# One tile in four of the first normalization on ScalarE, between the modulation and the second normalization

## The chip, the cores and the metric

The kernel runs on one core of a Trainium2 chip. The metric is the device time of one execution in microseconds; the time before is the median of three runs. The engines are named as the profile names them: PE (TensorE), PEld (its weight loads), DVE (VectorE), ACT (ScalarE), POOL (GpSimd), SP (SyncE).

## The reference

One layer: a modulated layer norm, a gated linear recurrence, a second modulated layer norm and a mixture of 8 experts of which each token takes the best two. x is 32 x 256 tokens of 128 values, f32.

```python
mod = (_silu(c) @ wmod).reshape(32, 6, 1, -1)
sa, ca, ga, sb, cb, gb = (mod[:, i] for i in range(6))      # ga, gb clamped away from 0
h = _layernorm(x) * (1 + ca) + sa
g, a, v = sigmoid(h @ Wg.T + bg), sigmoid(h @ Wd.T + bd), h @ Wv.T + bv
x = x + ga * (scan(h_t = a_t * h_{t-1} + (1 - a_t) * v_t) * g)
h = _layernorm(x) * (1 + cb) + sb
probs = softmax(h @ gate_w.T + gate_b); top 2 of 8
x = x + gb * sum over the two of prob * (relu(h @ w1 + b1) @ w2 + b2)
```

## The kernel before, in words

The 8192 tokens are 64 tiles of 128, in 16 groups of four tiles (`NG = 16`, `GT = 4`); a group is two sequences. The program is written out by hand, one instruction stream for each engine, each in order, with semaphores between them. It has two stages.

The first stage goes through the groups. For group g: DVE takes the statistics of x (`stats1`, line 845) and their variances (`variances`, line 856); the scales `rstd` and `nmr` are finished in batches of groups, by DVE itself for the batches in `QUICK` (the first two are group 0 and groups 1 to 3, lines 884 to 893, announced by `quick_scales`), by POOL for the others (`scales`, lines 537 to 553, announced by `slow_scales`). `normalize` (line 905) makes `xn` = x * rstd + nmr, one instruction for each of the four tiles. PE transposes (`turn_xn`, line 1296), ACT applies the modulation (`modulate`, line 630, gives `hT`), PE projects three times (`project`, line 1322), ACT makes `a`, `vs` and `tg` (`gates`, lines 638 to 646), DVE makes `u`, scans and gates (`scan`, lines 915 to 923, gives `r`), PE transposes `r` (`turn_r`, line 1328), DVE adds x (`residual`, line 928) and takes the second statistics (`stats2`, line 851). Three turns later the second norm follows: ACT `normalize2` (line 653), PE `turn_xn2`, ACT `modulate2` (line 662), PE `logits` and `turn_back`, ACT `payload` (line 669) and `copy_gb` (line 675, on which PE's next `turn_r` waits), besides a part of the weights in half precision (`w_high`, line 687) and `exps` (line 682). DVE chooses the experts (`choose`) and computes each token's row (`place_rows`, which ends in `idx`, line 1057), each as a chain of small steps laid between the larger instructions (`along`). POOL then scatters each token's row to memory, sorted by pair of experts (`scatter`, line 562), in the turns that `SCATTER_IN` names. SP loads the weights as `residual` gets done.

The second stage, from about 216 us on, is a loop over sorted tiles of 256 tokens: two expert layers on PE (lines 1449 to 1468), ReLU on ACT (line 748), the split in halves and the sum on DVE, and an indirect write on POOL (line 586).

The order around the change is that of ACT's stream. Ahead of its loop stand `modulate(0)`, `gates(0)`, `modulate(1)`. In each turn it runs `gates(turn + 1)`, `modulate2`, `modulate(turn + 2)`, `normalize2`, `payload`, `copy_gb`, `w_high`, `exps`. DVE has `normalize(0)` and `normalize(1)` ahead of its loop; group 2 is normalized after the scan of group 0 and group 3 after its residual, group 4 at the end of turn 1, and group g + 3 between the scan and the residual of g from turn 2 on. `XN_ACT` is the number of a group's tiles that ACT normalizes: with 0, ACT's own `normalize` (lines 615 to 623) is not called, and PE waits for `xn_ready` alone.

Of the kernel before, what the change touches and what calls it, by code (L numbers as in the profile page):

```python
# [35 lines left out]
NG = NT // GT  # L36
# [23 lines left out]

NORM2_IN = [()] * 2 + [(g,) for g in range(NG - 5)] + [(NG - 5, NG - 4), (NG - 3,), ()]
MOD2_IN = [()] * 3 + [(g,) for g in range(NG - 5)] + [(NG - 5, NG - 4), (NG - 3,)]
XN_ACT = 0
WP = 512
PAIRS = E * (E - 1) // 2
TW = 2 * P
# [21 lines left out]
def adaln_moe_kernel(nc, x, Wg, bg, Wv, bv, Wd, bd, gate_w, gate_b, w1, b1, w2, b2, c, wmod, out):  # L88
# [6 lines left out]
    with ExitStack() as ctx:  # L95
# [216 lines left out]
        def xrow(t):  # L312
            return xs[:, t, :]
# [4 lines left out]
        def after(eng, signal, count):  # L318

            if not (isinstance(count, int) and count <= 0):  # L320
                eng.wait_ge(signal, count)
# [4 lines left out]
        def batch_cols(x, n):  # L326

            _, first, second = BATCHES[n]
            if not second:
                return x[:, first[0] * GT:(first[-1] + 1) * GT]  # L330
            if not first:
                return x[:, NT + second[0] * GT:NT + (second[-1] + 1) * GT]
            return batch_pairs(x[:, first[0] * GT:first[0] * GT + 2 * (NT - AHEAD * GT)])
# [7 lines left out]
        def batch_part(x, n):  # L341
            _, first, second = BATCHES[n]
            x = x[:, 0:(len(first) + len(second)) * GT]
            return x.rearrange("p (b t) -> p b t", b=2) if first and second else x
# [8 lines left out]
        def scaled1(eng, g):  # L353
            scaled(eng, [g in first for _, first, _ in BATCHES].index(True))
# [246 lines left out]
        def _(act):  # L601
# [13 lines left out]
            def normalize(g):  # L615

                after(act, xnT_ready, g - 1)
                scaled1(act, g)
                for j in range(GT - XN_ACT, GT):
                    t = g * GT + j  # L620
                    ins = act.activation(xn[g % 2][:, j * P:(j + 1) * P], xrow(t), ACT.Identity,
                                         bias=nmr[:, t:t + 1], scale=rstd[:, t:t + 1])
                ins.then_inc(xna_ready, 1)

            def modulate(g):
                act.wait_ge(xnT_ready, g + 1)
                after(act, z_ready, 3 * (g - 1))
                for b in range(GB):
                    bb = g * GB + b
                    ins = act.activation(hT[g % 2][:, b * S:(b + 1) * S], bank[0][:, b * S:(b + 1) * S],  # L630
                                         ACT.Identity, bias=sa[:, bb:bb + 1], scale=ca1[:, bb:bb + 1])
                ins.then_inc(hT_ready, 1)

            def gates(g):
                k = g % 2
                act.wait_ge(z_ready, 3 * g + 1)
                after(act, r_ready, g - 1)
                act.activation(a[k][:, :], bank[2][:, :], ACT.Sigmoid, bias=bcol[:, 1:2]).then_inc(z_used, 1)
                act.wait_ge(z_ready, 3 * g + 2)
                for b in range(GB):  # L640
                    bb = g * GB + b
                    ins = act.activation(vs[k][:, b * S:(b + 1) * S], bank[3][:, b * S:(b + 1) * S], ACT.Identity,
                                         bias=gabv[:, bb:bb + 1], scale=gaN[:, bb:bb + 1])
                ins.then_inc(z_used, 1)
                act.wait_ge(z_ready, 3 * g + 3)
                act.activation(tg[k][:, :], bank[1][:, :], ACT.Sigmoid, bias=bcol[:, 0:1]).then_inc(z_used, 1)

            def normalize2(g):
                scaled2(act, g)
                after(act, xn2T_ready, g - 1)  # L650
                for j in range(GT):
                    t = g * GT + j
                    ins = act.activation(xn2[g % 2][:, j * P:(j + 1) * P], x1row(t), ACT.Identity,
                                         bias=nmr[:, NT + t:NT + t + 1], scale=rstd[:, NT + t:NT + t + 1])
                ins.then_inc(xn2_ready, 1)

            def modulate2(g):
                act.wait_ge(xn2T_ready, g + 1)
                after(act, back_ready, g if g < OTHER[0] else g - 1)
                for b in range(GB):  # L660
                    bb = g * GB + b
                    ins = act.activation(h2_tile(g)[:, b * S:(b + 1) * S], h2_bank(g)[:, b * S:(b + 1) * S],
                                         ACT.Identity, bias=sbc[:, bb:bb + 1], scale=cb1[:, bb:bb + 1])
                ins.then_inc(h2T_ready, 1)

            def payload(g):
                act.wait_ge(back_ready, g + 1)
                after(act, scattered[slot(g)], uses(g) * (16 * GT))
                act.activation(pay[:, tiles(g), 0:D], h2_bank(g)[:, :].rearrange("p (t d) -> p t d", t=GT), ACT.Copy
                               ).then_inc(h2_ready, 1)  # L670

            def copy_gb(g):
                act.wait_ge(gb_ready, g + 1)
                after(act, scattered[slot(g)], uses(g) * (16 * GT))
                act.activation(pay[:, tiles(g), GB0:GB0 + D].rearrange("p (b u) d -> p b u d", b=GB),
                               bank[4][:, 0:GB * D].rearrange("p (b d) -> p b d", b=GB).unsqueeze(2).to_broadcast(
                                   [P, GB, GT // GB, D]), ACT.Copy).then_inc(gb_copied, 1)

            def exps(sg):
                n = SGS[sg] * GT  # L680
                act.wait_ge(d_ready, sg + 1)
                act.activation(Ex[:, 0:n, :], L[:, 0:n, :], ACT.Sigmoid).then_inc(e_ready, 1)

            def w_high(n, arrived, f, hi, done):

                act.wait_ge(arrived[n // 2], 16)
                act.activation(hi[:, n * WP:(n + 1) * WP], f[:, n * WP:(n + 1) * WP], ACT.Copy).then_inc(done, 1)

            NP = E * H // WP
            if XN_ACT:  # L690
                for g in range(2):
                    normalize(g)
            act.wait_ge(setup_dve, DVE_MODA)
            modulate(0)
            if XN_ACT:
                normalize(2)
# [2 lines left out]
            modulate(1)  # L699
            act.wait_ge(setup_dve, DVE_MODB)  # L700
            for turn in range(NG):
                if XN_ACT and turn + 3 < NG:
                    normalize(turn + 3)
                if turn + 1 < NG:
                    gates(turn + 1)
                for g in MOD2_IN[turn]:
                    modulate2(g)
                if turn + 2 < NG:
                    modulate(turn + 2)
                for g in NORM2_IN[turn]:  # L710
                    normalize2(g)
                if turn == NG - 1:
                    normalize2(NG - 2)
                for g in MOD2_IN[turn]:
                    payload(g)
                if turn == NG - 1:
                    modulate2(NG - 2)
                copy_gb(turn)
                if turn == NG - 1:
                    payload(NG - 2)  # L720
                if 3 <= turn < 3 + NP:
                    w_high(turn - 3, w2_in, w2f, w2hi, w2_hi)
                if NG - NP <= turn:
                    w_high(turn - (NG - NP), w1_in, w1f, w1hi, w1_hi)
                if turn in CHOOSE_IN:
                    exps(CHOOSE_IN[turn])
# [53 lines left out]
        def _(dve):  # L780
# [116 lines left out]
            def normalize(g):  # L897

                if XN_ACT == GT:
                    return  # L900
                after(dve, xnT_ready, g - 1)
                scaled1(dve, g)
                for j in range(GT - XN_ACT):
                    t = g * GT + j
# [620 lines left out]
```

## Time and profile before

| | us |
|---|---|
| median of three runs | 525.93 |
| the runs | 524.76, 528.93, 525.93 |
| the profiled execution, its time | 528.29 |
| the profiled execution, its span | 526.5 |
| PE busy in the span | 419.7 (80%) |
| DVE busy | 444.2 (84%) |
| ACT busy | 298.6 (57%) |
| POOL busy | 219.1 (42%) |

The busy times are of the whole span, which has stages with different limits; the rows below take them apart. A timeline row gives the start, the time taken, the engine, the line and the tiles (output<-inputs); in square brackets stands how long the engine had been idle before it and what ended that. Rows of several instructions are merged (x4): the starts of consecutive rows then give the time that each one adds to its engine's stream, as instructions overlap a little.

### The profile page before, as it was taken

Reading aid. Unit: us, or ns where it says so; the run is one execution under the profiler, and the core shown is the slowest. Engines: PE = TensorE matmul, PEld = TensorE weight load, DVE = VectorE, ACT = ScalarE, POOL = GpSimd, SP = SyncE. Lnnn points to the kernel's source line nnn. Section 1 sums busy time; section 2 is a strip of 40 time slices with the busy share of each in tenths; the row PEclk is TensorE's granted clock in tenths of the full one; section 3 lists DMA queues with packets and bytes.
Section 4 is the critical chain, followed back from the end, with each engine's and each line's share of the span. In section 5 each row is a group of like instructions: output and inputs, shape, how many; then the busy total and the mean of one; then the engine's idle time right before and its main releaser. Section 6 shows DMA issues by size and latency. Waiting matters only on the chain.

```text
span 526.5 us, 14959 instructions
## 1 busy us (share of the span) xinstructions
PE 419.7 (80%) x4292; PEld 344.0 (65%) x4293; DVE 444.2 (84%) x1275; ACT 298.6 (57%) x757; POOL 219.1 (42%) x325
## 2 busy tenths in 40 slices
PE   3857898867867540699999999999999899989950
PEld 2424555644545540489898888988888788888850
DVE  5889899857668674899999999999999989998960
ACT  1547896767754510267665676656666555556530
POOL 7053233757776566013344333344333333333331
PEclk9989888988776555599999999999999999999995
DMA  8535343523312234313333322223322322222210
GB/s 241 151 101 168 92 169 111 198 95 123 119 64 106 105 124 151 81 53 82 83 84 107 97 75 80 77 75 94 84 74 78 75 72 66 71 72 72 66 39 0
DMA packets 48139, 51.04 MB, mean 97 GB/s; under 512 B 5455, under 2 KB 41760, under 8 KB 48083
## 3 DMA queue, kind: packets, MB, share of 16 engines
q1 hardware_dynamic: 39968, 33.17, 22.8%
q0 software_dynamic: 7040, 16.93, 8.9%
q8 instruction: 30, 0.49, 0.4%
q10 hardware_dynamic: 1074, 0.23, 0.2%
q14 instruction: 27, 0.21, 0.1%
HBM read 27.43 MB, written 24.70 MB: 99 GB/s over the span
## 4 chain that ended last, share of the span: by engine, by line
PE 38%; issue 19%; DVE 19%; POOL 9%; ACT 8%; another core or an unknown queue 2%; DMA 1%; SPq 1%; POOLq 0%; DVEq 0%; ACTq 0%
POOL sorted_rows L562 6%; ACT xs L748 5%; PE bank L1468 5%; PE bank L1466 5%; PE bank L1465 5%; PE bank L1449 4%; PE bank L1451 4%; PE bank L1450 4%; PE bank L1435 3%; DVE xs L1230 2%; PE bank L1461 2%; PE bank L1322 2%; DVE xn L905 2%; DVE hT L1243 2%
## 5 line engine op out<-in xcount | busy, mean ns | idle before, releaser
L586 POOL DMA_INDIRECT out_dram<-tg,midx x92 | 106.0, 1152 | 202.2 <-DVE tg L1251 188.2
L748 ACT ACTIVATE xs<-bank,bcols 128x256 f32<-128x256 f32 x368 | 139.7, 499 | 16.4 <-PE bank L1451 16.0
L1466 PE MATMUL bank<-w2hi,w2f 128*128 x736 | 122.0, 219 | 0.0
L1465 PE MATMUL bank<-w2hi,xs 128*128 x736 | 121.7, 219 | 0.0
L1232 DVE TENSOR_TENSOR w2f<-xs 128x1024 f16<-128x1024 f32 x92 | 112.7, 1225 | 3.2
L1449 PE MATMUL bank<-xh,w1hi 128*128 128x256 f16 x368 | 101.6, 276 | 0.1
L1451 PE MATMUL bank<-xh,w1lo 128*128 128x256 f16 x368 | 101.5, 276 | 0.0
L1450 PE MATMUL bank<-xl,w1hi 128*128 128x256 f16 x368 | 101.5, 276 | 0.0
L1468 PE MATMUL bank<-w2lo,xs 128*128 x736 | 101.1, 219 | 0.0
L758 ACT ACTIVATE xn<-bank,xs 128x128 f32<-128x128 f32 x92 | 28.8, 364 | 98.8 <-issue 60.5
L562 POOL DMA_INDIRECT sorted_rows<-pay,idx x64 | 65.2, 1018 | 33.3 <-issue 18.1
L1466 PEld LDWEIGHTS bank<-w2hi,w2f 128*128 128x128 f16 x736 | 72.0, 98 | 0.3
L1465 PEld LDWEIGHTS bank<-w2hi,xs 128*128 128x128 f16 x736 | 71.6, 98 | 0.2
L1230 DVE CAST xs<-xs 128x1024 f16<-128x1024 f32 x92 | 65.0, 707 | 2.4 <-ACT xs L748 2.0
L1322 PE MATMUL bank<-hT,wT 128*128 128x512 f32 x96 | 60.4, 749 | 2.6 <-ACT hT L630 2.6
L1468 PEld LDWEIGHTS bank<-w2lo,xs 128*128 128x128 f16 x736 | 56.4, 98 | 0.1
L1449 PEld LDWEIGHTS bank<-xh,w1hi 128*128 x368 | 36.4, 99 | 6.3 <-issue 1.7
L1451 PEld LDWEIGHTS bank<-xh,w1lo 128*128 x368 | 36.4, 99 | 4.7
L1450 PEld LDWEIGHTS bank<-xl,w1hi 128*128 x368 | 36.5, 99 | 4.3
L1461 PE MATMUL bank<-b2row,ones 128*128 x184 | 25.6, 221 | 8.6 <-DVE hT L1243 4.9
L1243 DVE SCALAR_TENSOR_TENSOR hT<-bank,xs,xn 128x128 f32<-128x128 f32 x92 | 27.9, 345 | 4.1 <-ACT xn L758 3.6
L1435 PE MATMUL bank<-ident,xs 128*128 128x128 f32 x94 | 19.4, 290 | 13.9 <-issue 8.1
(233 smaller groups left out, 707.6 us busy)
## 6 DMA issues: line engine op xcount, KB each, us to landing
xs<-sorted_rows SPq DMA_DIRECT2D x46, 260.0 KB
xs<-sorted_rows SPq DMA_DIRECT2D x47, 128.0 KB, 2.4
sorted_rows<-padt SPq DMA_DIRECT2D x10, 582.0 KB
w2f<-in_L_ffn_w_dram SPq DMA_DIRECT2D x4, 512.0 KB, 3.7
xs<-in_L_ffn_w_dram SPq DMA_DIRECT2D x4, 512.0 KB, 4.1
xs<-in_L_attn_x_dram SPq DMA_DIRECT2D x3, 512.0 KB, 8.6
out_dram<-tg,midx POOLq DMA_INDIRECT x92
sorted_rows<-pay,idx POOLq DMA_INDIRECT x64
```

Of the source, the lines that this page charges most:

```text
L562: pool.indirect_dma_start(sorted_rows, bass.IndirectOffsetOnAxis(idx[:, t:t + 1], 0), pay[:, slot(g) * GT + j, :], None).then_inc(scattere ...
L586: pool.indirect_dma_start(out_rows, bass.IndirectOffsetOnAxis(midx[k][:, t:t + 1], 0), yout[k][:, t, :], None, bounds_check=TOK - 1, oob_i ...
L748: ins = act.activation(hf[e][:, cc, :], bank[2 * e + cc // 2][:, (cc % 2) * TW:(cc % 2 + 1) * TW], ACT.Relu, bias=bcols[n % 2][:, e * HC + ...
L1230: dve.tensor_copy(hh[n % 2][e][:, :, :], hf[e][:, :, :]).then_inc(hh_ready, 1)
L1232: dve.tensor_tensor(hl[n % 2][e][:, :, :], hf[e][:, :, :], hh[n % 2][e][:, :, :], ALU.subtract).then_inc(hl_ready, 1)
L1322: pe.matmul(bank[1 + i][:, :], wT[:, i, :], hT[g % 2][:, :], start=True, stop=True).then_inc(z_ready, 1)
L1449: pe.matmul(o, whi, xh[n % 2][:, :], start=True, stop=False)
L1450: pe.matmul(o, whi, xl[n % 2][:, :], start=False, stop=False)
L1451: ins = pe.matmul(o, wlo, xh[n % 2][:, :], start=False, stop=True)
L1465: pe.matmul(o[t], hh[n % 2][e][:, cc, t * P:(t + 1) * P], whi, start=False, stop=False)
L1466: pe.matmul(o[t], hl[n % 2][e][:, cc, t * P:(t + 1) * P], whi, start=False, stop=False)
L1468: ins = pe.matmul(o[t], hh[n % 2][e][:, cc, t * P:(t + 1) * P], wlo, start=False, stop=(cc == HC - 1))
```

## The change

`XN_ACT` goes from 0 to 1, and in ACT's loop the call of `normalize(turn + 3)` goes from the head of the turn to the place between `modulate(turn + 2)` and `normalize2`.

```diff
-XN_ACT = 0
+XN_ACT = 1
@@ ACT's loop
             for turn in range(NG):
-                if XN_ACT and turn + 3 < NG:
-                    normalize(turn + 3)
                 if turn + 1 < NG:
                     gates(turn + 1)
                 for g in MOD2_IN[turn]:
                     modulate2(g)
                 if turn + 2 < NG:
                     modulate(turn + 2)
+                if XN_ACT and turn + 3 < NG:
+                    normalize(turn + 3)
                 for g in NORM2_IN[turn]:
                     normalize2(g)
```

With `XN_ACT = 1` these lines, unchanged, take effect as well. ACT's function, its calls ahead of the loop, DVE's count of tiles and PE's second wait:

```python
        def normalize(g):                                    # ACT
            after(act, xnT_ready, g - 1)
            scaled1(act, g)
            for j in range(GT - XN_ACT, GT):
                t = g * GT + j
                ins = act.activation(xn[g % 2][:, j * P:(j + 1) * P], xrow(t), ACT.Identity,
                                     bias=nmr[:, t:t + 1], scale=rstd[:, t:t + 1])
            ins.then_inc(xna_ready, 1)
...
        if XN_ACT:
            for g in range(2):
                normalize(g)
        act.wait_ge(setup_dve, DVE_MODA)
        modulate(0)
        if XN_ACT:
            normalize(2)
...
            for j in range(GT - XN_ACT):                     # DVE
...
            if XN_ACT:                                       # PE, turn_xn
                pe.wait_ge(xna_ready, g + 1)
```

## Rows read from the trace of the kernel before

**Rows 1.** Stretches: us, then PE, PEld, DVE, ACT, POOL busy (instructions), PEclk, DMA share, GB/s

```profile
18.60:92.00 73.40, 58.08 (x274) 34.75 (x271) 68.62 (x242) 53.12 (x112) 24.07 (x70) 0.91 0.37 120
92.00:160.00 68.00, 51.12 (x272) 33.86 (x272) 49.24 (x215) 47.84 (x104) 47.61 (x88) 0.85 0.32 117
160.00:216.00 56.00, 23.97 (x136) 19.52 (x135) 37.62 (x194) 14.02 (x32) 31.85 (x32) 0.51 0.32 119
216.00:526.00 310.00, 277.09 (x3588) 249.80 (x3588) 276.67 (x557) 179.28 (x506) 105.99 (x92) 0.97 0.28 74
```

**Rows 2.** Chain that ended last, start-up: start us, us, what

```profile
13.83 3.73 PE bank L1322 x4
...
17.58 1.03 ACT vs L642 x2
...
18.64 0.70 DVE u L915
```

**Rows 3.** Timeline of POOL

```profile
85.85 0.59 POOL L543 TENSOR_TENSOR newton<-rstd 128x16 f32<-128x16 f32 x1 [12.71 <-DVE rstd L874]
...
92.33 1.33 POOL L562 DMA_INDIRECT sorted_rows<-pay,idx  x1 [0.65 <-issue]
...
116.95 1.27 POOL L562 DMA_INDIRECT sorted_rows<-pay,idx  x1 [4.29 <-DVE idx L1057]
```

**Rows 4.** Timeline of ACT, start-up

```profile
12.25 1.02 ACT L630 ACTIVATE hT<-bank,sa,ca 128x256 f32<-128x256 f32 x2 [8.39 <-PE bank L1296]
...
15.93 0.69 ACT L638 ACTIVATE a<-bank,bcol 128x512 f32<-128x512 f32 x1 [2.67 <-PE bank L1322]
```

**Rows 5.** Timeline of DVE, start-up

```profile
16.49 0.17 DVE L893 SCALAR_TENSOR_TENSOR nmr<-total,rstd 128x12 f32<-128x12 f32 x1
...
18.64 0.69 DVE L915 SCALAR_TENSOR_TENSOR u<-a,vs 128x512 f32<-128x512 f32 x1 [0.63 <-ACT vs L642]
```

**Rows 6.** Timeline of DVE, groups 3 to 5

```profile
46.06 1.11 DVE L905 TENSOR_SCALAR xn<-xs,rstd,nmr 128x128 f32<-128x128 f32 x4
47.08 0.69 DVE L928 TENSOR_TENSOR pay<-bank,xs 128x512 f32<-128x512 f32 x1
...
55.66 0.69 DVE L928 TENSOR_TENSOR pay<-bank,xs 128x512 f32<-128x512 f32 x1 [1.62 <-PE bank L1328]
...
63.56 0.68 DVE L928 TENSOR_TENSOR pay<-bank,xs 128x512 f32<-128x512 f32 x1
```

**Rows 7.** Timeline of ACT, turns 3 and 6

```profile
50.13 1.65 ACT L653 ACTIVATE xn<-pay,nmr,rstd 128x128 f32<-128x128 f32 x4
51.67 0.60 ACT L669 ACTIVATE pay<-bank 128x512 f32<-128x512 f32 x1
...
71.31 0.69 ACT L646 ACTIVATE tg<-bank,bcol 128x512 f32<-128x512 f32 x1
```

**Rows 8.** Timeline of PE

```profile
13.76 4.85 PE L1322 MATMUL bank<-hT,wT 128*128 128x512 f32 x6
...
32.03 1.12 PE L1328 MATMUL bank<-ident,r 128*128 128x128 f32 x4 [4.78 <-DVE r L923]
...
36.55 1.98 PE L1322 MATMUL bank<-hT,wT 128*128 128x512 f32 x4 [0.53 <-ACT hT L630]
...
62.67 0.66 PE L1328 MATMUL bank<-ident,r 128*128 128x128 f32 x4 [0.40 <-DVE r L923]
```

**Rows 9.** Groups of ACT's instructions, 40 to 92 us: busy, mean ns | idle before, releaser

```profile
L642 ACT ACTIVATE vs<-bank,gabv,gaN 128x256 f32<-128x256 f32 x12 | 6.2, 574 | 2.3 <-PE bank L1322 2.3
...
L646 ACT ACTIVATE tg<-bank,bcol 128x512 f32<-128x512 f32 x7 | 4.8, 688 | 7.9 <-PE bank L1322 7.8
```

**Rows 10.** Timeline of ACT, scatters' stretch

```profile
105.04 0.60 ACT L669 ACTIVATE pay<-bank 128x512 f32<-128x512 f32 x1 [3.08 <-remote]
...
109.33 0.60 ACT L675 ACTIVATE pay<-bank 128x512 f32<-128x512 f32 x1 [3.69 <-remote]
...
172.64 1.02 ACT L662 ACTIVATE h2T<-bank,sbc,cb 128x256 f32<-128x256 f32 x2 [6.33 <-remote]
```

## The prediction

> **What bounds the kernel now.** I read the stretches first, then the chain that ended last, then the single engines' timelines around each stage. The table of stretches [rows 1] splits the 526.5 us into parts with different limits. From 18.6 to 92 us VectorE (DVE) is busy 68.62 of 73.4 us, ScalarE (ACT) 53.12: this is the part in which DVE sets the pace, and the diff takes work from DVE. From 92 to 160 us DVE is busy only 49.24 of 68 us and GpSimd (POOL) 47.61; from 160 to 216 us no engine is full. From 216 us on the experts' loop runs for 310 us, and none of the changed lines is in it. So at most the first 216 us can move by themselves, and the rest is shifted as a block.
>
> The chain that ended last [rows 2] shows how the first 19 us hang together: the first projection on TensorE (PE, line 1322), then ACT's `vs` (line 642), then DVE's first scan input `u` (line 915). Behind 92 us the pace is handed to POOL [rows 3]: it waits 12.71 us for DVE's seed of the variances (85.85), makes the scales, then issues scatters one after another from 92.33, and pauses again for 4.29 us until DVE's `idx` (116.95). A delay or a gain on DVE before 85.6 therefore moves POOL's whole run of scatters, and with it the tail and the loop.
>
> **The change, part by part.** The diff reads as a move of one call, but it also sets `XN_ACT` from 0 to 1. That switches on three more places: DVE's `normalize` makes three tiles in place of four, PE's `turn_xn` waits for `xna_ready` as well as `xn_ready`, and ACT gets `normalize(0)` and `normalize(1)` ahead of `modulate(0)` and `normalize(2)` ahead of `gates(0)`. In all 16 tiles of 128x128 move, no DMA.
>
> *Start-up, the largest term.* ACT's queue is in order. `normalize(1)` waits for the scales of the batch of groups 1 to 3, and `modulate(0)` now stands behind it. Before, `modulate(0)` ran at 12.25 us and `gates(0)` followed at 15.93 [rows 4]. The scales of that batch end with the `nmr` step at 16.49 + 0.17 = 16.66 us [rows 5]. DVE gets there one tile sooner, as group 0 has three tiles: one tile is 0.255 us (four take 46.06 to 47.08, 1.02 us [rows 6]). So 16.40. The ACT tile costs 0.385 us of queue: the trace has no such instruction on xs, the nearest row is `normalize2`, the same form, of which four take 50.13 to 51.67 = 1.54 us [rows 7]. `modulate(0)` then starts at 16.8, takes its 1.02 us [rows 4], and project(0) starts at about 17.9 instead of 13.76 [rows 8]: +4.1 us. Queued behind it are all of project(0), `turn_xn(1)`, `gates(0)` and, through `vs`, the scan of group 0 on DVE, which had waited just 0.63 us [rows 5]; nothing covers the delay, as DVE's next instruction is that scan. `normalize(2)` on ACT (0.385) lies under project(0), whose first four matmuls take 3.73 us [rows 2].
> Bounds of this term: 3.6 us if the ACT tile costs nothing in front of `modulate(0)` and PE takes up at once; 6.0 us if PE is still slow when project(1) comes. PE would now idle for some 4 us ahead of project(0), from 13.76 to 17.9. After a comparable idle of 4.78 us its four transposes took 1.12 us, where 0.66 is usual [rows 8], and four projections took 3.73 us early [rows 2] against 1.98 later [rows 8]. Project(0) was slow before too, so I take no extra, and up to 1.75 us for project(1).
>
> *DVE's tiles in the DVE-bound part.* Group 1's tile saves nothing, as DVE then waits for the scan anyway. Groups 2 to 11 are normalized on DVE between 18.6 and 92 us: 10 x 0.255 = 2.6 us at most. But behind the tiles stands `residual`, which waits for the transposes of `r`, and the tiles are its cover. In group 4 it waited 1.62 us (55.66), so there nothing is won; in group 5 the transposes run 62.67 to 63.33 and `residual` starts at 63.56, so 0.23 is left [rows 6, 8]. In the turns with `choose` or `place_rows` each removed tile leaves a dependent small step without a partner, which gives back about a third. I take 1.6 us; bounds 0.5 (if most turns behave as that of group 4) and 2.6.
>
> *After 92 us* four more tiles go (groups 12 to 15), but DVE is not full there. One or two lie ahead of an `idx` that POOL waits for [rows 3]: 0.3 us saved, bounds 0 and 0.7.
>
> *ACT's added work.* 13 tiles in the turns, 0.385 each, stand between `modulate` and `normalize2`. Delayed by them are `normalize2`, `payload`, `copy_gb`, the weights' halves and the next `gates`. From 40 to 92 us ACT waited 7.9 us ahead of `tg` and 2.3 us ahead of `vs`, almost all for PE [rows 9], seven turns of about 1.4 us: that hides 0.385 in most turns. Without that cover (at 71.31 `tg` follows its predecessor without a wait [rows 7]) a turn costs up to 0.385 on PE's logits and the next `turn_r`. I take 0.2 in all; bounds 0 and 13 x 0.385 = 5.0, of which a third at most seems open, 1.7. The waits that the new calls carry (scales, and `xn` free again) are met by then: the scales of groups 8 and later are made two turns ahead, those of groups 4 to 7 one or two. PE's wait on `xna_ready` comes a turn or more after ACT's tile.
> What the row says of engines: a tile costs 0.385 on ACT against 0.255 on DVE [rows 6, 7]. The Trainium skill, "ScalarE: Activation LUTs", Rules for kernel authors, advises adds and multiplies on VectorE rather than ScalarE. By that rule the move is a loss of 0.13 us for each of 16 tiles, 2.1 us, and the time would be 528.3 + 2.1 = 530.4; by the rows it is a loss only where ACT is on the path, so the sum leaves it out, and rival A is that rule's case.
>
> *Sum*: +4.1 - 1.6 - 0.3 + 0.2 = +2.4 us. The profiled execution took 528.29 us (span 526.5), 0.45% over the median 525.93 of the runs shown; 528.29 + 2.4 = 530.7, scaled to the median 528.3 us.
>
> **Rivals.**
> *A. ACT or a slow PE takes over* (the sum with its upper bounds). For it: ACT's tile is the dearer one, ACT has turns without waits, and PE gets a longer idle early. Against it: ACT waits over 10 us from 40 to 92 us [rows 9]. Start-up +6.0, ACT +1.7, savings 1.0: +6.7 us, 532.6.
> *B. Faster: late results on ACT are no longer met.* In the scatters' stretch ACT stands still 3.08 us (105.04) and 3.69 us (109.33) and once 6.33 us (172.64) on releases for which the profile shows no cause ("remote") [rows 10]. If these stalls belong to something with a time of its own (the scatters' transfers), a schedule shifted by 2.4 us can miss one. The price of the last is 6.3 us on the tail; the change turns faster once more than 2.4 us of it is gone: 528.3 - 6.3 = 522.0. Against it: the stalls came with the scatters, which shift too.
> *C. The start-up delay is covered*, and only savings are left: -1.6 - 0.3 = -1.9 us, 524.0. For it: POOL has idle time ahead of its first scales [rows 3]. Against it: that idle ends with DVE's seed, which stands behind the delayed scan.
> *D. The change does nothing to the path*: all tiles hidden on both sides, 525.9. Against it: the order of ACT's queue at start-up is plain in the code.
>
> **How the numbers follow.** Forecast 0.62 (+0.5 to +4.5 us: 526.4 to 530.4), A 0.18, B 0.08, C with D 0.12. The likeliest case gives 528.3. The range takes in C and most of A: 523.5 to 533.0, leaving out the far ends of A and B. About 1% is what a measurement of this kernel can tell from no change, 5.3 us: slower by that needs A (0.12 of its 0.18 lies above 531.2), faster needs nearly all of B and of C's savings (0.04). So same 0.84.
>
> **What would show it.** Right: ACT's first `hT` at about 16.8 us, DVE's first `u` at about 22.7, with 5 us of idle ahead of it in place of 0.63; three DVE tiles of 0.255 in each group and 16 ACT tiles on xs; POOL's first scatter at about 92.33 + 4.1 - 1.6 + 0.2 = 95.0; the loop's first matmuls some 2 us later, its length unchanged. Wrong: `u` of group 0 within 2 us of 18.6; DVE still as full, with more waits ahead of line 928 than now (then the savings were cover); ACT without waits ahead of `tg` in most turns (A); a stall on ACT near 172 us that is gone or doubled (B).

## The result, and the profile after

| | before | after |
|---|---|---|
| median, us | 525.40 | 530.78 |
| runs (number), us | 519.86 to 528.93 (10) | 527.85 to 532.15 (10) |
| ratio to before, 95% interval | | 1.0117 [1.0081, 1.0154] |
| the profiled execution, its time | 528.29 | 529.82 |
| the profiled execution, its span | 526.5 | 528.0 |

The change costs time: 5.4 us between the medians, 4.3 to 8.1 us by the interval (525.4 x 0.0081 and x 0.0154). The ratio is not the quotient of the two medians (1.0102 here); in the runs below the two differ by up to 0.003, and what follows goes by the ratio and its interval. The two profiled executions differ by only 1.5 us: that of the kernel before was a slow one, 2.9 us above its median, and that of the changed kernel lay 1.0 us below its own. So one pair of traces can't tell what the change costs. The changed kernel was timed twice more, each time beside the kernel before: 1.0081 [1.0047, 1.0115] and 1.0086 [1.0050, 1.0122].

The stretches of the changed kernel, shifted by the delay so that they answer to [rows 1] (same columns):

```profile
22.70:95.00 72.30, 55.32 (x274) 33.74 (x273) 66.59 (x232) 56.40 (x121) 24.18 (x70) 0.95 0.39 121
95.00:163.00 68.00, 54.95 (x275) 34.91 (x275) 49.22 (x214) 51.42 (x112) 47.11 (x88) 0.82 0.32 116
163.00:218.00 55.00, 23.15 (x130) 19.23 (x130) 37.12 (x191) 12.09 (x27) 32.00 (x32) 0.50 0.33 121
218.00:528.00 310.00, 278.01 (x3588) 250.99 (x3588) 276.47 (x557) 180.22 (x506) 106.03 (x92) 0.97 0.28 74
```

The DVE-bound part, from the first `u` to the first scatter, now runs from 23.30 to 95.40 us, 72.1 us where it took 73.7 (18.64 to 92.33), with 2.0 us less DVE work (66.59 for 68.62) and 3.3 us more ACT work (56.40 for 53.12). The loop's load is that of before. That leaves the first 23 us for the loss, which the experiments below put to the test. ACT's timeline there, which answers to [rows 4]:

```profile
10.41 0.49 ACT L621 ACTIVATE xn<-xs,nmr,rstd 128x128 f32<-128x128 f32 x1 [6.55 <-DVE nmr L893]
17.00 0.49 ACT L621 ACTIVATE xn<-xs,nmr,rstd 128x128 f32<-128x128 f32 x1 [6.09 <-DVE nmr L893]
17.40 1.00 ACT L630 ACTIVATE hT<-bank,sa,ca 128x256 f32<-128x256 f32 x2
18.30 0.48 ACT L621 ACTIVATE xn<-xs,nmr,rstd 128x128 f32<-128x128 f32 x1
20.69 0.69 ACT L638 ACTIVATE a<-bank,bcol 128x512 f32<-128x512 f32 x1 [1.91 <-PE bank L1322]
```

Line 621 is the new tile. The second one is `normalize(1)`: ACT stands still for 6.09 us until DVE's `nmr`, and the first `hT`, which needs the transposes that PE ends at 11.32 + 1.12 = 12.44 (first row below), starts right behind the tile at 17.40. In the trace before it started at 12.25. PE and DVE hand the wait on; PE's timeline [rows 8], then DVE's [rows 5, 6]:

```profile
11.32 1.12 PE L1296 MATMUL bank<-ident,xn 128*128 128x128 f32 x4 [3.93 <-DVE xn L905]
...
18.54 4.52 PE L1322 MATMUL bank<-hT,wT 128*128 128x512 f32 x6 [4.41 <-ACT hT L630]
...
24.81 1.98 PE L1322 MATMUL bank<-hT,wT 128*128 128x512 f32 x4 [1.09 <-ACT hT L630]
```

```profile
16.79 0.17 DVE L893 SCALAR_TENSOR_TENSOR nmr<-total,rstd 128x12 f32<-128x12 f32 x1
17.00 0.86 DVE L905 TENSOR_SCALAR xn<-xs,rstd,nmr 128x128 f32<-128x128 f32 x3
...
23.30 0.69 DVE L915 SCALAR_TENSOR_TENSOR u<-a,vs 128x512 f32<-128x512 f32 x1 [5.25 <-ACT vs L642]
...
49.81 0.86 DVE L905 TENSOR_SCALAR xn<-xs,rstd,nmr 128x128 f32<-128x128 f32 x3
50.64 0.69 DVE L928 TENSOR_TENSOR pay<-bank,xs 128x512 f32<-128x512 f32 x1
...
59.13 0.69 DVE L928 TENSOR_TENSOR pay<-bank,xs 128x512 f32<-128x512 f32 x1 [1.80 <-PE bank L1328]
```

DVE's wait ahead of the first `u` is 5.25 us in place of 0.63. Group 4's `residual` still waits, 1.80 us for 1.62. POOL's timeline, which answers to [rows 3], has the same gaps as before (12.50 for 12.71, 4.15 for 4.29), only later:

```profile
88.84 0.22 POOL L543 TENSOR_TENSOR newton<-rstd 128x16 f32<-128x16 f32 x1 [12.50 <-DVE rstd L874]
...
95.40 1.22 POOL L562 DMA_INDIRECT sorted_rows<-pay,idx  x1 [0.65 <-issue]
...
120.44 1.27 POOL L562 DMA_INDIRECT sorted_rows<-pay,idx  x1 [4.15 <-DVE idx L1057]
```

ACT's groups from 40 to 92 us [rows 9] show its waits shrink, `vs` 0.5 us for 2.3 and `tg` 4.3 for 7.9, while the new tile lies there without a wait of its own:

```profile
L642 ACT ACTIVATE vs<-bank,gabv,gaN 128x256 f32<-128x256 f32 x14 | 7.3, 585 | 0.5 <-PE bank L1322 0.5
L646 ACT ACTIVATE tg<-bank,bcol 128x512 f32<-128x512 f32 x6 | 4.2, 694 | 4.3 <-PE bank L1322 4.2
L621 ACT ACTIVATE xn<-xs,nmr,rstd 128x128 f32<-128x128 f32 x7 | 3.6, 512 | 0.0
```

The late releases in the scatters' stretch [rows 10] are still there, in ACT's timeline at 110.06, 112.93 and 175.17:

```profile
110.06 0.60 ACT L669 ACTIVATE pay<-bank 128x512 f32<-128x512 f32 x1 [3.54 <-remote]
...
112.93 0.60 ACT L675 ACTIVATE pay<-bank 128x512 f32<-128x512 f32 x1 [2.28 <-remote]
...
175.17 1.02 ACT L662 ACTIVATE h2T<-bank,sbc,cb 128x256 f32<-128x256 f32 x2 [6.35 <-remote]
```

### The profile page after: what moved, and what is told of

Read it like the earlier page. It is cut to its first block, busy times and chain, and to the rows that moved or that the text cites. A ratio compares the mean times of both kernels' runs of the same rounds, so it can differ in the third digit from the quotient of the medians.

```text
span 528.0 us, 14974 instructions
## 1 busy us (share of the span) xinstructions
PE 420.3 (80%) x4292; PEld 344.7 (65%) x4293; DVE 441.0 (84%) x1259; ACT 305.1 (58%) x773; POOL 218.9 (41%) x325
## 4 chain that ended last, share of the span: by engine, by line
PE 39%; issue 20%; DVE 16%; POOL 10%; ACT 8%; another core or an unknown queue 2%; DMA 1%; SPq 1%; POOLq 0%; DVEq 0%; ACTq 0%
POOL sorted_rows L562 6%; ACT xs L748 6%; PE bank L1466 5%; PE bank L1468 5%; PE bank L1465 5%; PE bank L1449 5%; PE bank L1450 4%; PE bank L1451 4%; PE bank L1435 2%; PE bank L1461 2%; DVE xs L1230 2%; PE bank L1355 2%; DVE st L845 1%; PE bank L1322 1%
## 5 line engine op out<-in xcount | busy, mean ns | idle before, releaser
L748 ACT ACTIVATE xs<-bank,bcols 128x256 f32<-128x256 f32 x368 | 139.7, 499 | 16.8 <-PE bank L1451 16.5
L1465 PEld LDWEIGHTS bank<-w2hi,xs 128*128 128x128 f16 x736 | 72.1, 98 | 0.1
L1322 PEld LDWEIGHTS bank<-hT,wT 128*128 128x128 f32 x96 | 19.4, 231 | 21.3 <-issue 12.2
```

The lines of the kernel that those rows point to most:

```text
L748: ins = act.activation(hf[e][:, cc, :], bank[2 * e + cc // 2][:, (cc % 2) * TW:(cc % 2 + 1) * TW], ACT.Relu, bias=bcols[n % 2][:, e * HC + ...
L1322: pe.matmul(bank[1 + i][:, :], wT[:, i, :], hT[g % 2][:, :], start=True, stop=True).then_inc(z_ready, 1)
L1465: pe.matmul(o[t], hh[n % 2][e][:, cc, t * P:(t + 1) * P], whi, start=False, stop=False)
```

## The experiments

The theory after the result: the loss is the start-up wait behind `normalize(1)`, and the tiles taken from DVE in the turns give back a little. Rivals: the new place of the call in the turn costs time; ACT's added work costs time; the late releases moved. Each ratio is to the kernel before, timed beside it on the same chip. Its medians there were 526.54 us for the first four kernels below, 526.73 for the next four, 523.27 beside the kernel before itself, and 525.93 for the last three: so the chips differ by up to 3.5 us.

**The wait alone.** The kernel before, with no tile moved; `modulate(0)` only waits for the scales of groups 1 to 3.

```diff
             act.wait_ge(setup_dve, DVE_MODA)
+            scaled1(act, 1)
             modulate(0)
```

> The kernel before, with one wait added: ACT's modulate(0) waits for the scales of groups 1 to 3, no tile moves. Theory S (the start-up wait is the loss, the removed DVE tiles give part of it back): project(0) about 4.6 us later, nothing given back, so the time +4 to +5 us (about 530). Rival A (ACT's 13 tiles in the turns are the loss): +0 to +1 us, as no ACT work is added. Rival N (the late releases in the scatters' stretch have a time of their own and take up a shift): +0 to +2 us.

Measured: 530.66 us, ratio 1.0110 [1.0066, 1.0153], as much as the whole change. ACT's timeline and DVE's show the same delay with no tile on ACT at all:

```profile
17.33 1.02 ACT L630 ACTIVATE hT<-bank,sa,ca 128x256 f32<-128x256 f32 x2 [13.47 <-DVE nmr L894]
...
23.34 0.69 DVE L916 SCALAR_TENSOR_TENSOR u<-a,vs 128x512 f32<-128x512 f32 x1 [4.75 <-ACT vs L642]
```

**The turns alone, the start alone.** The changed kernel with ACT's tile only in groups 3 to 15 (`XNG` stands for `XN_ACT` in the loops and waits), then only in groups 0 to 2.

```diff
+XNG = [int(g >= 3) for g in range(NG)]      # the second kernel: int(g < 3)
...
-                for j in range(GT - XN_ACT):
+                for j in range(GT - XNG[g]):
...
-                if XN_ACT:
-                    pe.wait_ge(xna_ready, g + 1)
+                if XNG[g]:
+                    pe.wait_ge(xna_ready, sum(n > 0 for n in XNG[:g + 1]))
```

> The change without its start-up part: ACT makes the fourth tile of groups 3 to 15 only, groups 0 to 2 are normalized on DVE alone. Theory S: no delay of modulate(0), the DVE tiles of groups 3 to 15 are saved, so -1.5 to -2.5 us against the kernel before (about 523). Rival A: as the changed kernel or slower, +3 to +6 us. Rival N: within 1 us of before.

> The other half alone: ACT makes the fourth tile of groups 0 to 2 only, DVE all tiles of the others. Theory S: the delay of modulate(0) of 4.6 us, of which group 2's tile gives back 0.2: +4 to +5 us, no less than the changed kernel less 0.5 us. Rival A: +0 to +1 us. Rival N: +0 to +2 us.

Measured: the turns alone 525.02 us, 0.9988 [0.9956, 1.0019]; the start alone 530.44 us, 1.0080 [1.0045, 1.0115]. So the loss is the start's. The gain of the turns, 0.6 us by the ratio, is less than the 1.5 to 2.5 that were expected, and too small for the runs to tell from nothing.

**`normalize(1)` behind `modulate(0)`.** The changed kernel, all 16 tiles on ACT, with the set-up order `normalize(0)`, `modulate(0)`, `normalize(1)`, `gates(0)`, `modulate(1)`, `normalize(2)`.

```diff
-                for g in range(2):
-                    normalize(g)
+                normalize(0)
             act.wait_ge(setup_dve, DVE_MODA)
             modulate(0)
             if XN_ACT:
-                normalize(2)
+                normalize(1)
             act.wait_ge(setup_dve, DVE_GATES)
             gates(0)
             modulate(1)
+            if XN_ACT:
+                normalize(2)
```

> The changed kernel with its set-up calls put in another order: ACT runs normalize(0), modulate(0), normalize(1), gates(0), modulate(1), normalize(2); all 16 tiles stay on ACT. Theory S: normalize(1) now waits where ACT waits for the first projection anyway, so the start-up delay falls from 4.6 us to under 0.5 and the time is 1 to 2.5 us under that of the kernel before (about 523 to 524). Rival A: still +3 to +5 us. Rival N: within 1 us of before.

Measured: 524.62 us, 0.9980 [0.9951, 1.0009]. ACT's timeline: the wait for `nmr` is still 3.43 us, but it stands behind `hT` and under PE's first projection.

```profile
10.64 0.49 ACT L621 ACTIVATE xn<-xs,nmr,rstd 128x128 f32<-128x128 f32 x1 [6.78 <-DVE nmr L894]
12.77 1.02 ACT L630 ACTIVATE hT<-bank,sa,ca 128x256 f32<-128x256 f32 x2 [1.64 <-PE bank L1297]
17.22 0.50 ACT L621 ACTIVATE xn<-xs,nmr,rstd 128x128 f32<-128x128 f32 x1 [3.43 <-DVE nmr L894]
```

DVE's first `u` starts at 19.23. One change of order takes the loss away; that the result beats the kernel before is not shown, as the interval reaches 1.0009.

**The call at the head of the turn.** The changed kernel with the call where it stood, and then the same with the set-up order of the experiment above.

```diff
             for turn in range(NG):
+                if XN_ACT and turn + 3 < NG:
+                    normalize(turn + 3)
                 if turn + 1 < NG:
                     gates(turn + 1)
...
-                if XN_ACT and turn + 3 < NG:
-                    normalize(turn + 3)
                 for g in NORM2_IN[turn]:
```

> The changed kernel with the call put back to the head of ACT's turn (the place it has in the text before); set-up and all 16 ACT tiles as in the change. It tells what the place is worth. Theory S (the start-up wait is the loss): the same +4.7 us at the first scan; the place matters little, since gates has 2.5 us or more of slack ahead of DVE's scan: within 1.5 us of the changed kernel. Rival P (the place is what costs): 2 us or more under the changed kernel if the new place is the bad one, 2 us or more over it if the old one was.

> The set-up order that lets modulate(0) go ahead of normalize(1), and the call at the head of ACT's turn. Theory S: like the kernel with that set-up order and the new place, -1 to -2 us against before. Rival P: 2 us or more away from that kernel.

Measured: 530.96 us, 1.0077 [1.0046, 1.0107], and 526.46 us, 0.9982 [0.9950, 1.0015]. Each is the same, within its interval, as its partner with the call behind `modulate`. The traces do show what the old place does, in ACT's timeline of the first of the two:

```profile
38.41 0.49 ACT L621 ACTIVATE xn<-xs,nmr,rstd 128x128 f32<-128x128 f32 x1 [7.65 <-POOL nmr L553]
```

`normalize(4)` at the head of turn 1 waits 7.65 us for scales that POOL makes, ahead of `gates(2)`; the `u` of group 4 starts at 55.70 us there, at 53.83 with the changed place. With the better set-up order it is 50.84 against 49.48. That is an advantage of 1.9 and 1.4 us in the traces, which the times can neither confirm nor exclude.

**Two tiles.** The changed kernel with the better set-up order and two tiles of each group on ACT.

```diff
+XNG = [2 for g in range(NG)]
```

> ACT makes two tiles of each group, with the set-up order that lets modulate(0) go ahead of normalize(1). It tells whether DVE's saving grows with the tiles. Theory S: up to the first scatter the saving grows from 2.4 to 3.5 to 5 us, less where residual then waits for the transposes; the time 2 to 4 us under that of the kernel before. Rival A (ACT's work becomes the bound): the saving stops growing or turns, 0 to +3 us.

Measured: 527.02 us, 1.0001 [0.9974, 1.0028], not the 2 to 4 us less that were expected, and not to be told from one tile (0.9980 [0.9951, 1.0009]). The waits of the DVE-bound stretch, 18.6 to 92 us (line waited for: us in total, times, longest):

```profile
ACT tg L649 <- PE bank L1326: 10.3, 7, 5.8
...
DVE pay L932 <- PE bank L1332: 5.5, 7, 2.2
...
DVE u L919 <- ACT vs L645: 1.6, 1, 1.6
```

`residual` (here line 932) waits 5.5 us for PE in seven places. In the first trace of before it was 3.0 in three, in the second, below, 0.9 in two, and with one tile and the same set-up order 1.3 in three. Of the 5.5 us, 2.2 fall behind a projection that took 3.68 us with PE's granted clock at its half level (66.47), a dip such as every kernel here has at some group. Up to there the second tile gained nothing: from the first `u` to that of group 5 it is 38.5 us with two tiles (19.68 to 58.20) and with one (19.23 to 57.68), though DVE made a tile less in each group. That its tiles turned into waits for the chain through ACT and PE is the likely reading of the six other waits; the times don't show it.

**Both kernels again.** The changed kernel, then the kernel before, each against the kernel before.

> The changed kernel itself, beside the others on one chip: its trace gave +2.5 us at the last idx but its time +5.4 us. Theory S: the trace's shift is the lasting part, +2 to +4 us over the kernel before; the rest was the spread of the scatters' stretch. Rival N (the change makes late releases in the scatters' stretch more frequent): again +5 us or more.

> The kernel before itself, for a second trace and for what a comparison of it with itself gives. Theory S: its stages up to the last idx lie within 0.5 us of the first trace but for shifts at the granted clock's changes (the 1.62 us wait of residual in group 4), so the trace's savings of 2 to 2.8 us are real, and ratio 1.00 within 0.4%. If the stages of the two traces of one kernel differ by 1.5 us or more, the savings read from single traces are no better known than that.

Measured: 530.08 us, 1.0081 [1.0047, 1.0115], +4.3 us, between what the two expectations name; and 523.09 us, 0.9998 [0.9977, 1.0019]. The second trace of the kernel before has a span of 521.0 us, 5.5 us less than the first. It comes from the chip on which this kernel's median is some 3 us lower than on the others, so the chip may have a part in it. Of the 5.5 us, 2.8 are gained by the start of the loop and 2.7 in the loop (309.1 us for 311.8), which these traces don't explain. Ahead of the loop two differences are plain. PE's granted clock around group 4's projection (columns of [rows 1]), the first trace and then the second:

```profile
50.00:52.00 2.00, 2.00 (x14) 1.52 (x14) 1.93 (x5) 2.00 (x6) 1.38 (x3) 1.00 0.98 310
52.00:55.40 3.40, 3.40 (x8) 1.62 (x7) 2.00 (x6) 2.38 (x6) 2.68 (x9) 0.50 0.20 73
```

```profile
50.00:52.00 2.00, 2.00 (x15) 1.64 (x15) 1.90 (x6) 2.00 (x6) 1.27 (x3) 1.00 1.04 322
52.00:55.40 3.40, 3.40 (x16) 1.94 (x15) 3.33 (x10) 3.33 (x7) 2.75 (x9) 1.00 0.28 102
```

In one execution PE falls to the half level, 1.2 of 2.4 GHz, for 3.4 us; in the other it stays at full speed. It was as busy ahead in both: all of the 2 us from 50, and 1.2 of the 2 us from 48. The 1.62 us of wait that [rows 6] show ahead of group 4's `residual` come with this dip, and the second trace has neither; from the `u` of group 5 on (59.91 and 58.34 us) it is 1.6 us ahead. And three small steps of DVE in the tail, the first trace and then the second:

```profile
203.72 0.15 DVE L1201 COPY tcols<-sums 128x1 f32<-128x1 f32 x1 [1.20 <-DVE place L1200]
203.78 0.15 DVE L1202 SCALAR_TENSOR_TENSOR full<-sums,place 128x1 f32<-128x1 f32 x1
205.17 0.16 DVE L1204 SCALAR_TENSOR_TENSOR over<-place,sums 128x1 f32<-128x1 f32 x1 [1.24 <-DVE full L1202]
205.25 0.15 DVE L1206 TENSOR_TENSOR full<-full,sums 128x1 f32<-128x1 f32 x1
207.28 0.16 DVE L1207 TENSOR_TENSOR tcols<-full,sums 128x1 f32<-128x1 f32 x1 [1.88 <-remote]
```

```profile
201.21 0.15 DVE L1201 COPY tcols<-sums 128x1 f32<-128x1 f32 x1
201.28 0.15 DVE L1202 SCALAR_TENSOR_TENSOR full<-sums,place 128x1 f32<-128x1 f32 x1
201.47 0.16 DVE L1204 SCALAR_TENSOR_TENSOR over<-place,sums 128x1 f32<-128x1 f32 x1
201.54 0.15 DVE L1206 TENSOR_TENSOR full<-full,sums 128x1 f32<-128x1 f32 x1
201.73 0.16 DVE L1207 TENSOR_TENSOR tcols<-full,sums 128x1 f32<-128x1 f32 x1
```

4.3 us of waits between steps of one engine, there in one execution and not in the other. The first changed trace had none of these three, so the pair of first traces hid part of the change's cost. At the fourth `idx` the two traces of the kernel before are 1.7 us apart, so by the expectation's own measure the savings read from single traces are known no better than that.

**The parts and the whole again, on one chip.**

> ACT's tile for groups 3 to 15 only, with nothing added at start-up, timed again. By the prediction's terms of the savings (-1.6, -0.3, +0.2): -1.7 us. By the first time of this kernel: -0.6 us (ratio 0.9988), and by a comparison of traces that have no wait ahead of group 4's residual (before's second trace, idx 3: -1.0): -1.0 us.

> ACT's tile for groups 0 to 2 only, timed again on the same chip as the whole change. By the prediction's start-up term: +4.1 us. By the first time of this kernel: +4.2 us (ratio 1.0080).

> The changed kernel a third time, beside its two parts. If the parts add (prediction): it lies below the start-up part by what the turns' part saves, 1.7 us by the prediction, 0.6 to 1.0 us by the first times. If the savings are lost once the start is late (a later stretch has other waits): it lies within 0.5 us of the start-up part, at +4 to +5 us.

Measured: the turns alone 526.03 us, 1.0016 [0.9982, 1.0049]; the start alone 530.08 us, 1.0092 [1.0063, 1.0122]; the whole 529.81 us, 1.0086 [1.0050, 1.0122]. The expectation that the parts add by the prediction's 1.7 us did not come true: the whole lies 0.3 us from the start alone. Starts of the same instructions in these traces, in us (the last column is the end of the span):

| | first `u` | `u` of group 4 | first scatter | fourth `idx` | loop's first transposes | end |
|---|---|---|---|---|---|---|
| before | 18.64 | 50.28 | 92.33 | 160.61 | 214.69 | 526.51 |
| before, second | 19.20 | 50.38 | 90.74 | 158.90 | 211.86 | 520.95 |
| turns alone | 18.61 | 49.31 | 88.96 | 157.87 | 211.83 | 522.53 |
| turns alone, second | 19.07 | 49.78 | 89.44 | 158.44 | 212.38 | 523.28 |
| 16 tiles, better set-up order | 19.23 | 49.48 | 89.72 | 158.25 | 212.31 | 523.18 |
| start alone | 23.22 | 54.41 | 94.84 | 163.34 | 217.33 | 528.74 |
| start alone, second | 22.71 | 54.44 | 97.52 | 165.49 | 217.41 | 528.27 |
| whole | 23.30 | 53.83 | 95.40 | 163.06 | 216.56 | 528.01 |
| whole, second | 22.77 | 53.30 | 95.14 | 163.34 | 217.45 | 528.92 |
| whole, third | 22.80 | 53.01 | 93.88 | 159.97 | 210.94 | 521.79 |

Up to the `u` of group 4 the rows of one kernel agree within 0.9 us and the parts add: start alone +4.0 to +4.2, turns alone -0.5 to -1.1, whole +2.6 to +3.6, all against the two traces of before. At the first scatter the turns alone are 1.3 and 1.8 us ahead of the second trace of before (none of the three has a dip between 41 and 88 us). At the fourth `idx` 0.5 and 1.0 are left. One place where this is given back is `residual` of group 13, ahead of which no kernel has a tile on DVE: DVE gets there earlier and waits longer. It waited 2.42 us in the second trace of before, and here is DVE's timeline of the turns alone and of their second trace:

```profile
138.91 0.69 DVE L931 TENSOR_TENSOR pay<-bank,xs 128x512 f32<-128x512 f32 x1 [2.99 <-issue]
```

```profile
140.20 0.69 DVE L931 TENSOR_TENSOR pay<-bank,xs 128x512 f32<-128x512 f32 x1 [3.85 <-PE bank L1331]
```

This wait is 2.85 us in the first trace of before and anything from 0.75 to 5.45 in the fourteen traces, so its part in the loss is read from these traces and not shown by an experiment. Behind the fourth `idx` the two traces of before disagree. Against the second nothing is left at the loop; against the first the turns alone are 2.9 and 2.3 us ahead, of which 1.6 come with that trace's dip. What parts the two is the three waits between DVE's small steps: the first has them, as both traces of the turns alone do, and the second has none. Such waits stand in ten of the fourteen traces: in all five with tiles on ACT and no late start, in one of two of before, in four of seven with the late start. Whether the change brings them on is open.

## Why the prediction was right or wrong

**The start-up wait**, taken at +4.1 us with bounds 3.6 and 6.0: right, in mechanism and size. ACT's first `hT` came at 17.40 (16.8 forecast), the first `u` at 23.30 (22.7) with 5.25 us ahead of it (about 5), the first scatter at 95.40 (95.0). About 0.5 us of the lateness is this execution's own: `nmr` came at 16.79, where [rows 5] less one tile give 16.24; the two later traces have it at 16.18 and 16.21, and `u` at 22.77 and 22.80. The start alone measures 4.2 and 4.8 us in the times (526.54 x 0.0080, 525.93 x 0.0092), and the wait alone 5.8 (526.54 x 0.0110), with no tile moved. PE did not stay slow: project(1) took 1.98 us, so the upper bound's 1.75 did not arise.

**DVE's tiles in the DVE-bound part**, taken at -1.6 (bounds 0.5 and 2.6): right as far as the first scatter, where the turns alone are 1.3 and 1.8 ahead. From the `u` of group 4 to that of group 9 they gain 0.84 us on the second trace of before in both of their traces, 0.17 a turn: two thirds of the tile's 0.255, as the prediction took it. Wrong was what came next: the prediction let the gain pass to the end. **The step that failed** is the one in the first part, that "a delay or a gain on DVE before 85.6 therefore moves POOL's whole run of scatters, and with it the tail and the loop", and with it the 0.3 us of more saving after 92 us. For the delay it holds. Of the gain 0.5 and 1.0 us are left at the fourth `idx`, and in the times it doesn't show: 0.9988 and 1.0016, -0.6 and +0.8 us, where the terms gave -1.7 (0.9968, inside the first interval, outside the second), and the whole is no faster than the start alone. The two kernels with all 16 tiles and the better set-up order, 0.9980 and 0.9982, give -1.1 and -0.9 us, with intervals that reach from -2.6 us to over nothing. None of the four measures the forecast 1.7, though three of their intervals reach it; about 1 us of gain may pass to the end. What becomes of it behind the fourth `idx` stays open.

**The sum.** +2.4 us was forecast; the three timings of the change are +6.1, +4.3 and +4.5 us by their ratios (525.4 x 0.0117, 526.73 x 0.0081, 525.93 x 0.0086). With the measured terms the mean of start alone (4.5) and turns alone (0.1) is +4.6, inside all three intervals. The forecast, 528.3 to 525.93, is a ratio of 1.0045, below all three intervals. 530.78 lies in the range (523.5 to 533.0) and just above the likeliest case's own (526.4 to 530.4), in the part that was kept for rival A's slow PE, which did not come: there the range held by luck. The later two, +4.3 and +4.5 us, lie at the upper end of the likeliest case's +0.5 to +4.5. The 1% which the prediction named as the limit between no change and slower lies inside all three intervals; the first ratio is above it, the other two are below.

**The basis.** The savings and their covers were read from one trace. Its 1.62 us in group 4, the ground for "there nothing is won", comes with a dip of PE's clock that the next trace of the same kernel does not have. The span of that trace is 5.5 us above the next one's, taken on a faster chip, and that is as large as the effect.

**ACT's added work**, 0.2: no run measures it by itself, and none speaks against it. The tile adds 0.40 us to ACT's stream (17.00 to 17.40; 0.385 forecast), while ACT's waits from 40 to 92 us shrank. **Rival A** is refuted for one tile: the late set-up order alone makes the loss, and with the order mended 16 tiles on ACT cost nothing that the runs can tell. At two tiles the traces point to its mechanism, and the times do not show it. The rule of the Trainium skill weighed in the prediction ("ScalarE: Activation LUTs", Rules for kernel authors) would make the turns alone slower. Tile by tile the trace agrees with it, 0.40 us on ACT for 0.255 on DVE; but the turns alone are ahead by 0.5 to 1.1 us at the `u` of group 4, and in the times there is no difference, so on an engine with waits to spare that loss does not reach the end here.

**Rival B**, that a shifted schedule misses a late release: not what decided, as the first two traces of the changed kernel keep the stall (6.35 and 7.62 us). But the stall can be missing. In the third, ACT's `h2T` near 170 us waited 2.30 us, and for PE:

```profile
168.50 1.02 ACT L662 ACTIVATE h2T<-bank,sbc,cb 128x256 f32<-128x256 f32 x2 [2.30 <-PE bank L1346]
```

That execution has the shortest span of any with the late start, 521.79 us. The stall is missing in it and in the second of the start alone, and is 6.2 to 7.6 us in the other twelve traces; the shift alone does not decide it. **Rivals C and D** are refuted by the first `u` and by the start alone.

## What to carry to other kernels

On an in-order queue, look at what a call waits for before what it costs: a tile of 0.4 us, placed ahead of work that was ready, held the kernel for over 4 us, and the same tile placed behind it cost nothing that the runs could tell. Read a flag's other uses as carefully as the diff's lines: the moved call made no difference here that the runs could tell, and the loss came from set-up lines that the diff does not show. When the terms of a sum are about a microsecond, take the cover of each from two traces of the kernel before, on one chip, and pass a gain on to the end only through stretches without waits for other engines.

## What was not expected of the hardware

- Executions of one kernel differ in pieces of 1 to 2 us that have nothing to do with the edit. PE's clock dips to the half level at one group or another: in the second trace of the start alone twice between 50 and 76 us, so that four projections took 3.31 and 3.59 us where 1.98 is usual (its PE timeline):

```profile
56.00 3.31 PE L1325 MATMUL bank<-hT,wT 128*128 128x512 f32 x4
...
72.11 3.59 PE L1325 MATMUL bank<-hT,wT 128*128 128x512 f32 x4
```

- DVE's dependent small steps in the tail are held up to 2.6 us, two or more in a row, in ten of the fourteen traces and not at all in the other four; the cause is open.
- The late releases on ACT come in nearly every trace, but 2 of 14 lack the largest. In the first trace of before the transposes of PE that this `h2T` reads had ended at 167.29 (166.20 + 1.09), 5.3 us ahead of it; the cause is open.
